# Third pair's bias work behind the second convolution result, the last regrouping over two queues, the first m's operands in pieces

### What does this kernel compute?

```python
# x: (32, 64, 1024); every product is float32
att   = softmax(mlp(cond))                       # (32, 8)
y     = einsum('boi,bih->boh', einsum('bk,koi->boi', att, weight), x) + (att @ bias_k)[:, :, None]
# attention, 4 heads of 256 over the 64 rows: Q, K, V = y * signed vectors
attn  = where(causal, sigmoid(4 * scores * 256 ** -0.5), 0)
x     = x + attn @ V
# grouped convolution along the 1024 columns: 4 groups, 9 taps, then a bias per sample and channel
c     = conv1d(x, conv_w, padding=4, groups=4) + (cond @ c_weight.T + fside)[:, :, None]
# low-rank experts
gate  = softmax over the 16 best of 64 router scores, 0 elsewhere
z     = c @ A_w.T                                # 512 columns, 8 for each expert
out   = x + 2 * ((z * gate) @ B_w.T)
```

### Which lines change?

The third pair's bias part (`cprod` and its sum) is no longer done within `masked` but after `conv_out(c, 1)`, ahead of `b_low(0)`; GpSimd's `x_low` in that step waits for `attnT` instead of `cprod`. Of the second of the four `a_lo` pieces (blocks 2 and 3 of 8), GpSimd makes block 2 and VectorE block 3 alone. The last pair's transfers of its second sample, groups 1 to 3, are issued by ScalarE after `query_out`. For the first pair, ScalarE copies the second half of `wn` in place of VectorE, `x_third_load` comes after `agg_out(0, 0)`, `m_lo` is made in two pieces of two heads, and the load of the last piece of `a` is issued later, after the weight transfers of `wt_sb`. The split of `router` into `router` and `gated` leaves the order as it was.

```diff
--- before.py
+++ after.py
@@ -237,6 +237,7 @@
         m_mm = sem("m_mm")
         m_rdy = sem("m_rdy")
         mlo_rdy = sem("mlo_rdy")
+        mlo_first = sem("mlo_first")
         xhi_rdy = sem("xhi_rdy")
         xlo_rdy = sem("xlo_rdy")
         ax_mm = sem("ax_mm")
@@ -359,7 +360,7 @@
                 wait(sp, x1_rdy, n * 2 + 2)
                 wait(sp, c_mm, n * 2)
                 for j in range(1 if is_first(pair) else 2):
-                    for g in range(1 if is_second(pair) and j else G):
+                    for g in range(1 if (is_second(pair) or is_last(pair)) and j else G):
                         lo = j * S + g * GC
                         sp.dma_start(xg[:, j, g, 0:M + 1],
                                      x1_sb[par][lo:lo + GC, :, 0:M + 1]).then_inc(xg_in[j * G + g], 16)
@@ -528,9 +529,8 @@
                         wait(pool, y_rdy, n * 2 + 1 + j)
                         bind(4 * j, 4).then_inc(k_rdy, 1)
 
-            def a_low(i):
-
-                qs = slice(i * Q // PIECES, (i + 1) * Q // PIECES)
+            def a_low(i, qs):
+
                 pool.wait_ge(a_hi_rdy, i + 1)
                 nc.gpsimd.tensor_tensor(a_lo[:, qs], a_raw[:, qs], a_hi[:, qs].bitcast(F32),
                                         ALU.subtract).then_inc(a_lo_pool, 1)
@@ -557,10 +557,11 @@
                     x_rest_second()
                 if is_second(a):
                     pool.wait_ge(c_step, 3)
-                    a_low(0)
+                    a_low(0, slice(0, 2))
                     bind_k((1, 0))
+                    a_low(1, slice(2, 3))
                 if is_first(f):
-                    pool.wait_ge(c_step, 5)
+                    pool.wait_ge(attn_rdy, 3)
                 if a is not None and not is_first(a) and not is_second(a):
                     x_low(a)
                 if is_first(f):
@@ -604,7 +605,7 @@
             nc.scalar.activation(bias_bc[0][:, :, 0, :], ps_z[0][:, 0:2 * S].rearrange("p (b s) -> p b s", b=2),
                                  ACT.Copy).then_inc(bias0_rdy, 1)
             act.dma_start(toep_sb[:], toep).then_inc(toep_in, 16)
-            for i in range(1, PIECES):
+            for i in range(1, PIECES - 1):
                 a_load(i)
 
             def a_high(i):
@@ -665,8 +666,9 @@
 
             def regroup_rest(pair):
 
-                act.wait_ge(x1_rdy, 4)
-                act.wait_ge(c_mm, 2)
+                n = number(pair)
+                act.wait_ge(x1_rdy, n * 2 + 2)
+                act.wait_ge(c_mm, n * 2)
                 for g in range(1, G):
                     lo = S + g * GC
                     act.dma_start(xg[:, 1, g, 0:M + 1],
@@ -738,7 +740,7 @@
                     regroup_second(c)
                 if f is not None:
                     query_out(f)
-                if is_first(f):
+                if is_first(f) or is_last(c):
                     regroup_rest(c)
                 if f is not None:
                     router_exp(f)
@@ -747,8 +749,10 @@
                 if a is not None:
                     scores_tanh(a)
                 if is_first(a):
+                    act.wait_ge(wkc_rdy, 2)
+                    nc.scalar.activation(wn_sb[0][S:P, S:P], wkc[S:P, 1], ACT.Copy).then_inc(wn0_rdy, 1)
+                    agg_out(0, 0)
                     x_third_load()
-                    agg_out(0, 0)
                 if is_first(c):
                     a_high(0)
                     a_high(1)
@@ -767,6 +771,7 @@
                     for j in range(2):
                         act.dma_start(wt_sb[0][j * S:(j + 1) * S, j * S:(j + 1) * S],
                                       agg_sb[0][4 + j:P:B, :]).then_inc(wt_in[0], 16)
+                    a_load(PIECES - 1)
                     agg_out(1, 0)
                     agg_out(1, 1)
                 if is_first(c):
@@ -839,8 +844,7 @@
                 dve.wait_ge(wk_step, form + 1)
                 nc.vector.reduce_sum(wkc[:, form], wk_prod[form], AX.X).then_inc(wkc_rdy, 1)
                 dve.wait_ge(wkc_rdy, form + 1)
-                for lo in ((0,), (0, S))[form]:
-                    nc.vector.tensor_copy(dst[0][lo:lo + S, lo:lo + S], wkc[lo:lo + S, form]).then_inc(done, 1)
+                nc.vector.tensor_copy(dst[0][0:S, 0:S], wkc[0:S, form]).then_inc(done, 1)
 
             dve.wait_ge(cond_mm, 4)
             nc.vector.reciprocal(cinv[:], ps_c[1][:, NK:NK + 1]).then_inc(cinv_rdy, 1)
@@ -858,7 +862,7 @@
                                     ALU.subtract).then_inc(xlo_rdy, 1)
 
             def a_low(i):
-                qs = slice(i * Q // PIECES, (i + 1) * Q // PIECES)
+                qs = slice(i * Q // PIECES + (i == 1), (i + 1) * Q // PIECES)
                 dve.wait_ge(a_hi_rdy, i + 1)
                 nc.vector.tensor_tensor(a_lo[:, qs], a_raw[:, qs], a_hi[:, qs].bitcast(F32),
                                         ALU.subtract).then_inc(a_lo_rdy, 1)
@@ -936,6 +940,8 @@
                 nc.vector.tensor_scalar(gate[:, 1, :], gate[:, 0, :], gsum[:, 1:2], SCALING,
                                         ALU.mult, ALU.mult).then_inc(gate_rdy, 1)
 
+            def gated(f):
+                n = number(f)
                 wait(dve, gate_rdy, n + 1)
                 wait(dve, t_mm, n)
                 e0 = ZW // RANK
@@ -958,6 +964,11 @@
                 nc.vector.scalar_tensor_tensor(out=attnT[:], in0=th[:], scalar=1.0,
                                                in1=mask_st[:].unsqueeze(1).to_broadcast([P, H, S]),
                                                op0=ALU.add, op1=ALU.mult).then_inc(attn_rdy, 1)
+                if not is_third(pair):
+                    bias_part(pair)
+
+            def bias_part(pair):
+                n = number(pair)
                 if is_first(pair):
                     bias_mask(pair, 0)
                     bias_mask(pair, 1)
@@ -1001,11 +1012,14 @@
                                           .rearrange("p (h t) -> p h t", h=H)).then_inc(m_rdy, 1)
                 wait(dve, m_rdy, n * 2 + 2)
                 wait(dve, ax_mm, n * 2)
-                for j in range(2):
-                    rows = slice(j * S, (j + 1) * S)
-                    nc.vector.tensor_tensor(m_lo[rows, :, rows], ps_s[rows, 0:H * S]
-                                            .rearrange("p (h t) -> p h t", h=H),
-                                            m_hi[rows, :, rows].bitcast(F32), ALU.subtract).then_inc(mlo_rdy, 1)
+                for heads in (((0, 2), (2, H)) if is_first(pair) else ((0, H),)):
+                    hs = slice(*heads)
+                    for j in range(2):
+                        rows = slice(j * S, (j + 1) * S)
+                        nc.vector.tensor_tensor(m_lo[rows, hs, rows], ps_s[rows, heads[0] * S:heads[1] * S]
+                                                .rearrange("p (h t) -> p h t", t=S),
+                                                m_hi[rows, hs, rows].bitcast(F32), ALU.subtract
+                                                ).then_inc(mlo_rdy if heads[1] == H else mlo_first, 1)
 
             def zt_low(pair):
                 n = number(pair)
@@ -1082,6 +1096,8 @@
                     pair_weights(1, wn_sb, wn0_rdy)
                 if f is not None:
                     router(f)
+                if f is not None:
+                    gated(f)
                 if is_last(f):
                     final((f[0], 0), 1)
                 if a is not None:
@@ -1101,6 +1117,7 @@
                 if c is not None:
                     conv_out(c, 1)
                 if is_first(f):
+                    bias_part(a)
                     b_low(0)
                     b_low(1)
                 if is_first(a):
@@ -1244,7 +1261,9 @@
                 passes = ((m_hi, x_hi[par]), (m_hi, x_lo[par]), (m_lo, x_hi[par]))
                 for h, i in ((0, 0), (0, 1), (2, 0), (2, 1), (0, 2), (1, 0), (1, 1), (1, 2),
                              (2, 2), (3, 0), (3, 1), (3, 2)):
-                    if (h, i) == (0, 2):
+                    if (h, i) == (0, 2) and is_first(pair):
+                        pe.wait_ge(mlo_first, 2)
+                    if (h, i) == ((2, 2) if is_first(pair) else (0, 2)):
                         wait(pe, mlo_rdy, n * 2 + 2)
                     w, m = passes[i]
                     last = nc.tensor.matmul(ps_y[h // 2][:, (h % 2) * HD:(h % 2 + 1) * HD], w[:, h, :],
@@ -1408,7 +1427,7 @@
                     z_first(0)
                 elif f is not None:
                     if is_second(f):
-                        pe.wait_ge(a_lo_pool, 1)
+                        pe.wait_ge(a_lo_pool, 2)
                         pe.wait_ge(a_lo_rdy, PIECES - 1)
                     z_product(f)
                 if is_last(f):
```

### Where does the old version spend its time?

One profiled execution on the slowest core, in us unless ns is written; L12 is line 12 of the kernel. 1 busy time (PEld: TensorE's weight loads), 2 busy tenths in 40 slices (PEclk: granted clock), 3 DMA queues, 4 the chain that ended last, 5 costly groups with the idle time before them and its releaser, 6 DMA issues.

```text
span 351.6 us, 8063 instructions
## 1 busy us (share of the span) xinstructions
PE 345.4 (98%) x2811; PEld 320.4 (91%) x2811; DVE 229.7 (65%) x635; ACT 84.4 (24%) x169; POOL 110.9 (32%) x84
## 2 busy tenths in 40 slices
PE   7999999999999999999999999999999999999996
PEld 6789889999899999989899998989999898999895
DVE  5878997847565674756568475655847565583543
ACT  5325460402213040221304022130402213030210
POOL 4345027132242413224241322424132242411110
PEclk9999999999999999999999999999999999999999
DMA  6968545324242433414252251424225142502202
GB/s 222 363 181 251 115 152 118 87 82 88 95 77 86 103 82 88 107 58 84 79 111 78 85 111 60 82 74 111 83 86 110 55 87 76 106 5 80 42 30 91
DMA packets 41319, 35.87 MB, mean 102 GB/s; under 512 B 16400, under 2 KB 33368, under 8 KB 41304
## 3 DMA queue, kind: packets, MB, share of 16 engines
q1 hardware_dynamic: 38516, 29.82, 33.4%
q10 hardware_dynamic: 2788, 5.85, 5.0%
HBM read 17.65 MB, written 9.46 MB: 77 GB/s over the span
## 4 chain that ended last, share of the span: by engine, by line
PE 90%; DVE 5%; SPq 1%; DMA 1%; issue 1%; ACT 1%; POOL 0%; ACTq 0%; DVEq 0%; POOLq 0%
PE ps_c L1267 16%; PE ps_y L1206 8%; PE ps_z L1335 7%; PE ps_z L1392 7%; PE ps_z L1391 7%; PE ps_z L1396 7%; PE ps_z L1344 7%; PE ps_z L1336 7%; PE ps_y L1250 6%; PE ps_s L1224 4%; PE ps_s L1235 2%; PE ps_t L1352 2%; SPq L364 1%; DMA xg<-x_sb 1%; DVE a_lo L863 1%
## 5 line engine op out<-in xcount | busy, mean ns | idle before, releaser
L548 POOL TENSOR_TENSOR c_lo<-c_sb,c_hi 128x1024 fp32r<-128x1024 f32 x15 | 36.0, 2399 | 126.6 <-ACT c_hi L729 120.0
L1267 PE MATMUL ps_c<-toep_sb,xg 128*128 128x128 f32 x512 | 64.4, 278 | 0.4 <-DMA xg<-x_sb 0.4
L1267 PEld LDWEIGHTS ps_c<-toep_sb,xg 128*128 128x128 f32 x512 | 59.9, 191 | 1.7 <-DMA xg<-x_sb 0.5
L1335 PE MATMUL ps_z<-a_hi,c_hi 128*128 128x264 f32 x224 | 60.0, 300 | 0.0
L517 POOL TENSOR_TENSOR kT<-yT,qk 128x512 f32<-128x512 f32 (+1 forms) x32 | 32.2, 1027 | 79.0 <-DVE yT L880 79.0
L1336 PE MATMUL ps_z<-a_lo,c_hi 128*128 128x264 f32 x224 | 56.6, 283 | 0.0
L1060 DVE TENSOR_TENSOR o_sb<-ps_z,x_sb 128x512 f32<-128x512 f32 x30 | 20.7, 691 | 49.2 <-PE ps_z L1396 49.2
L1391 PE MATMUL ps_z<-b_hi,zt_hi 128*128 128x512 f32 x112 | 43.7, 390 | 0.0
L1392 PE MATMUL ps_z<-b_lo,zt_hi 128*128 128x512 f32 x112 | 43.7, 390 | 0.0
L1336 PEld LDWEIGHTS ps_z<-a_lo,c_hi 128*128 128x128 f32 x224 | 42.3, 189 | 0.0
L1335 PEld LDWEIGHTS ps_z<-a_hi,c_hi 128*128 128x128 f32 x224 | 42.2, 188 | 0.0
(11 more groups left out here) (192 smaller groups left out, 570.1 us busy)
## 6 DMA issues: line engine op xcount, KB each, us to landing
out<-o_sb SPq DMA_DIRECT2D x31, 256.0 KB, 2.0
xg<-x_sb SPq DMA_DIRECT2D x121, 64.5 KB, 2.5
x_sb<-in_x SPq DMA_DIRECT2D x15, 512.0 KB, 3.5
a_raw<-in_a_t ACTq DMA_DIRECT2D x4, 528.0 KB, 6.4
b_raw<-in_b_t ACTq DMA_DIRECT2D x4, 512.0 KB, 6.1
bias_bc<-bias_d SPq DMA_DIRECT2D x31, 64.0 KB, 3.2
wk<-in_pair_w SPq DMA_DIRECT2D x2, 256.0 KB, 4.6
toep_sb<-in_toep ACTq DMA_DIRECT2D x1, 512.0 KB, 4.1
```

What stands on the lines that cost most here:

```text
L548: nc.gpsimd.tensor_tensor(c_lo[:], c_sb[:], c_hi[:].bitcast(F32), ALU.subtract).then_inc(clo_rdy, 1)
L1267: last = nc.tensor.matmul(ps_c[j][:, g * P:(g + 1) * P], xg[:, j, g, k:k + M], toep_sb[:, g, k, :], start=(k == 0), stop=(k == 1))
L1335: nc.tensor.matmul(bank, c_hi[:, q, :], a_hi[:, q, cols], start=(q == 0), stop=False)
```

### How long did it take before?

| | |
|---|---|
| time, median of 3 | 353.46 us |
| the profiled execution's own time | 353.48 us |
| its span | 351.6 us, granted clock 1.0 |
| matrix unit (PE) | 345.4 us busy (98%), weight loads 320.4 us |
| VectorE (DVE) | 229.7 us (65%) |
| ScalarE (ACT) | 84.4 us (24%) |
| GpSimd (POOL) | 110.9 us (32%) |
| DMA | 35.87 MB, mean 102 GB/s |
| chain that ended last | PE 90%, DVE 5%, SPq 1%, DMA 1%, issue 1%, ACT 1% |

### Faster or slower?

New time over old: 1.0084, so slower.

The changed kernel takes 356.45 us, the median of 8 executions (354.33 to 357.80), against 353.26 us before (352.82 to 353.98). The ratio is 1.0084, 95% interval 1.0060 to 1.0109: about 3.0 us slower, 2.1 to 3.9.

What follows compares the result with a forecast made beforehand. The matrix unit is busy 345.4 of 351.6 us, so only the fill and the drain could move the time. -0.1 + 0.5 - 0.3 = +0.1 us, no change: 353.5 us, range 352.7 to 354.2.

Steps and rivals of the forecast that it cites:

- the fill: First pair's m: at most 0.12 us from the weights' copy, a 0.31 us `m_lo` wait removed, little lasting; counted -0.1 us.
- the third pair's stage: Third pair: 0.84 us of bias work added ahead of `b_lo`, less 0.3 gained before it; about +0.5 us, not given back.
- the tail: Last regrouping: three issues on ScalarE's queue remove the convolution's 0.36 us wait; -0.3 us.
- the late load: Last piece of `a`, around the first regrouping: could cost the same as the fill's 0.1 us gain; not in the sum.
- worst case: First regrouping delayed 0.7 us, `b_lo` path costing 0.5, tail gaining nothing: 354.7 us; slower given 0.12.
- The third pair's bias work: Bias product and sum, 0.42 us each, stand ahead of all four `b_lo` pieces, on the first output's third-pass path.
- the earlier `attnT`: Third pair: less `a_lo` work on VectorE shortens the m product's 0.22 us wait and the weight load's 0.38; 0.3 us gained.
- a quarter of `a_lo`: Third pair: one quarter leaves VectorE; three pieces took 3.59 us, so half a piece is 0.6 us.
- within its slack: Last regrouping: ScalarE's added issues move the exponential back about 0.5 us, which its slack covers.

### Why was the prediction wrong?

The forecast was 353.5 us and no change, as the sum of -0.1 us in the fill, +0.5 in the third pair's stage and -0.3 in the tail, with nothing for the late load. The kernel takes 356.45 us.

**Main cause.** The load of the last 528 KB piece of `a`, issued at 20.6 us instead of with the other pieces, is in flight until about 26.1 us. The eight small transfers of the first regrouping, which bring the first pair's rows into the order that the convolution reads, are issued at 22.7 to 26.6 us. They land in 5.1 us, median, instead of 3.4, and the matrix unit waits 2.2 us ahead of the first convolution. With the load back in its early place and all else changed, the kernel is 1.0014 times the one before instead of 1.0084: 2.5 of the 3.0 us, by the ratios. With the late load alone in the old kernel it is 1.0092 times, 3.3 us.

**What it is of the load.** It is the bytes, not the 0.48 us that ScalarE needs to issue them. With 16 KB issued in that place the ratio is 1.0009, with 264 KB 1.0033, with 528 KB 1.0084. The 264 KB had landed about 0.6 us after the first small transfer was issued, and the small transfers landed in 3.1 us; the 528 KB were in flight beside them for about 3.4 us. Four of the small transfers stand on SyncE's queue and the load on ScalarE's: those four landed in 5.2 us with the load beside them and in 3.1 without. The Trainium skill, "DMA: Bandwidth & Descriptors", section "Queues, rings and completion order", says that SyncE's and ScalarE's queues are rings on the same 16 engines and that each engine takes turns between the queues packet by packet. By that rule the small transfers share each engine with the load although they were issued elsewhere; the trace agrees, with the 5.2 us against 3.1.

**The half clock.** The unit was busy 0.08 us from 26 to 28 us, and from 30 to 33 us its clock was 0.50, the 1.2 GHz level. The two halves of the first convolution and the product between them took 6.10 us instead of 4.43. The forecast had no such term. It strikes in part of the executions: four of 8 have the lower mean clock and took 357.44 us, median; the other four took 355.24. So at the full clock too the kernel is about 2 us slower than the one before (353.26). The Trainium skill, "TensorE: Matmul & The Clock Gate", section "What's actually happening", says that an idle matrix unit is gated to 1.2 GHz and gets 2.4 GHz back once it has been kept busy; the trace agrees, with 0.50 after the idle stretch and 1.00 again from 34 us, though the clock fell only after the unit had started again at 28.25.

**The step that failed.** The forecast said that the late load "could cost the same around the first regrouping" as the fill gains, 0.1 us, put its worst case at 0.7 us, and left it out of the sum. It measured 2.5 us within the change and 3.3 us alone. The trace before had what was needed: from 24 to 28 us the DMA engines were already 85% busy, from 26 to 28 us 94%, and the first convolution began at 26.30 without a listed wait, but behind transfers that land 2.6 to 3.6 us after issues at 22.6 us and later. There was hardly any slack to spend: with the last regrouping alone changed the first convolution waited 0.5 us, and with the bias work alone moved 0.2 us, though neither touches the first regrouping.

**The fill's gain**, 0.1 us forecast, isn't shown. The 0.31 us wait for `m_lo` went in all four profiled executions that have `m_lo` in pieces. But the second pair's products start at 20.75, 21.32, 21.40 and 21.49 us in these, and at 20.96, 20.99, 21.30 and 21.40 in the four without the pieces, so the start of 20.75 in the changed kernel is no gain that repeats.

**The third pair's bias work**, +0.84 us less 0.3 for the earlier `attnT` forecast: the mechanism was right, and a net of 0.5 close. From the scores' start to the end of the third pass it is 13.88 to 13.96 us in the five profiled executions with the bias work moved, 13.91 in the changed kernel, and 13.20 to 13.32 in the three without: 0.6 to 0.7 us. From `m_lo` to the last `b_lo` it is 7.52 us before and 8.31 with the bias work alone moved, +0.79, close to the 0.84 us of its two instructions. Moved alone it costs 1.0019 in time, 0.7 us.

**The earlier `attnT`**, 0.3 us gain forecast, gave about 0.1. The product of m has no wait left in the trace after, but its result is read by ScalarE only behind two `b_hi` pieces, 45.28 to 47.29 us, and `m_lo` waits 0.87 us for `m_hi`, 0.42 before. `m_lo` starts 4.78 to 4.82 us after the scores in the four executions with the earlier `attnT` and 4.87 to 5.01 in the four without. The forecast said that a quarter of `a_lo` leaves VectorE; what left is half of one of the four pieces of `a_lo`, an eighth, and its 0.6 us was worked out for that half. That the net 0.5 came near is in part luck: the before trace has the longest way to `m_lo` of these, 5.01 us.

**The tail**, -0.3 us forecast: the 0.36 us wait is gone, in the changed kernel and with the split of the last regrouping alone. The traces give 0.4 and 0.3 us less behind the third pass. The exponential came 1.99 us after the query's copy instead of 1.61, and the gate's subtraction behind it 2.85 us after it in both, so it was within its slack, as forecast. The time of the split alone shows no gain (1.0002, 0.9993 to 1.0011).

### What carries over to other kernels?

Before a bulk load is moved, look at which small transfers on a critical path will be in flight with it, on any queue, and how busy the DMA engines are there: 528 KB issued 2 us ahead of a regrouping cost 2.5 us here, the same place with 16 KB nothing that could be measured. A wait that isn't listed may be one that is met with nothing to spare, and a matrix unit that is made to idle can lose nearly as much again at the half clock (2.2 us of waiting and 1.67 us behind it here). Work moved behind an instruction is free only where that engine waits later: here it left a stretch that ends on another engine and entered one that VectorE's own order bounds.

### What did the runs show of the hardware that wasn't expected?

In the changed kernel the granted clock fell after the unit had started again: all but idle from 26 to 28 us, full clock at 28 to 29, 0.50 from 30 to 33. With the late load alone the wait was 2.8 us, up to 28.90, and the clock was 0.50 from 28 to 34 us, so there it fell while the unit was still idle. Waits of 1.1 and 0.6 us were followed by no fall. The cost of bytes beside small transfers isn't proportional: 264 KB left the landing at 3.1 us and 528 KB took it to 5.1 us, as the smaller load had landed when most of the small transfers were issued.
